# A tower of small transformer layers on eight cores: sign step first on VectorE, expert layer two with its first two pairs in one step, step order laid out anew

**Profiler page.** How to read it: one execution, slowest core, us unless ns; L and a number is a source line. 1 busy time by engine, 2 the same in 40 slices (tenths; PEclk the granted TensorE clock), 3 DMA queues, 4 the chain that set the end, 5 groups by cost and what they waited for, 6 DMA issues and landing times.

```text
span 290.8 us, 5613 instructions; the slowest of 8 cores (288.3 to 290.8 us)
## 1 busy us (share of the span) xinstructions
PE 274.3 (94%) x2011; PEld 134.6 (46%) x2011; DVE 220.8 (76%) x567; ACT 153.2 (53%) x215; POOL 140.5 (48%) x269
## 2 busy tenths in 40 slices
...
DMA packets 4595, 4.10 MB, mean 14 GB/s; under 512 B 3320, under 2 KB 3768, under 8 KB 4440
## 3 DMA queue, kind: packets, MB, share of 16 engines
...
q10 hardware_dynamic: 128, 0.20, 0.3%
...
HBM read 3.12 MB, written 0.52 MB: 13 GB/s over the span
## 4 chain that ended last, share of the span: by engine, by line
PE 77%; DVE 16%; issue 3%; ACT 2%; POOL 1%; POOLq 0%; DVEq 0%; ACTq 0%
PE g_bank L1318 29%; PE c_bank L1487 20%; PE s_bank L1471 14%; PE m_bank L1318 6%; DVE neg_max L1112 4%; PE s_bank L1340 3%; DVE ln_stats L1051 1%; PE s_bank L1318 1%; DVE ln_moments L1054 1%; PE g_bank L1410 1%; PE g_bank L1405 1%; DVE shift L1123 1%; DVE ln_d L1062 1%; POOL x_sign L718 1%; PE g_bank L1457 1%
## 5 line engine op out<-in xcount | busy, mean ns | idle before, releaser
L843 ACT ACTIVATE probs<-s_bank,exp_scale 128x1024 f32<-128x1024 f32 x64 | 71.4, 1115 | 51.2 <-PE s_bank L1471 51.0
L1112 DVE TENSOR_REDUCE neg_max<-m_bank 128x2 f32<-128x1020 f32 x64 | 78.1, 1221 | 23.6 <-PE m_bank L1318 23.1
L1487 PE MATMUL c_bank<-probs,xn 128*64 128x512 f32 (+1 forms) x256 | 65.8, 612 | 0.0
L1471 PE MATMUL s_bank<-z_all,xt 64*128 64x512 f16 x384 | 52.3, 378 | 1.1 <-ACT probs L843 1.1
L710 POOL TENSOR_TENSOR ln_r<-ln_var,minus_half 128x4 f32<-128x4 f32 x16 | 17.3, 1083 | 48.5 <-DVE ln_var L1056 48.5
L726 POOL TENSOR_TENSOR z_all<-z_whole,z_all 128x512 f16<-128x512 f32 x16 | 18.5, 1157 | 32.6 <-ACT z_whole L818 32.5
L1471 PEld LDWEIGHTS s_bank<-z_all,xt 64*128 64x128 f16 x384 | 15.6, 94 | 28.8 <-ACT probs L843 11.9
L1318 PE MATMUL m_bank<-xt,z_all 64*128 64x510 f16 x128 | 24.7, 382 | 2.4 <-DVE neg_max L1112 2.1
L1487 PEld LDWEIGHTS c_bank<-probs,xn 128*64 128x64 f32 (+1 forms) x256 | 14.0, 135 | 26.5 <-issue 25.6
L1340 PE MATMUL s_bank<-idb 128*128 128x128 bf16 x282 | 23.7, 247 | 1.6 <-POOL idb L625 1.6
L1340 PEld LDWEIGHTS s_bank<-idb 128*128 128x128 bf16 x282 | 20.6, 113 | 6.5 <-issue 3.1
...
## 6 DMA issues: line engine op xcount, KB each, us to landing
...
z_all<-shift_rows SPq DMA_DIRECT2D x16, 2.0 KB
sum_rows<-context SPq DMA_DIRECT2D x16, 4.0 KB
...
```

What stands on the lines that cost most here:

```text
L843: a.activation(probs[m % PROBS][:], s_pair[:], ACT.Exp, scale=exp_scale[:, p:p + 1]).then_inc(probs_ready.sem, 1)
L1112: v.tensor_reduce(neg_max[:].rearrange("p (q s t) -> p q s t", q=PAIRS, s=2)[:, p, :, t], m_pair[:, :, 0:T], axis=AX, op=ALU.max, negate=T ...
L1471: last = t_.matmul(s_bank[s], xt1[b % 2][half(s), x_part, columns(j)], z_all[half(s), p, z_part, :], start=n == 0, stop=n == 2, skip_group ...
L1487: last = t_.matmul(c_bank[s * D:(s + 1) * D, :], xn1[b % 2][0:keys, j, :], probs[q % PROBS][0:keys, s, :], start=j == 0, stop=j == NB - 1, ...
```

**Starting point.**

| | before |
|---|---|
| median of 3 runs, us | 293.95 (293.37 to 294.6) |
| span of the profiled execution, slowest core, us | 290.8 (cores: 288.3 to 290.8) |
| TensorE matmul busy | 274.3 us, 94% |
| VectorE busy | 220.8 us, 76% |
| ScalarE busy | 153.2 us, 53% |
| GpSimd busy | 140.5 us, 48% |
| share of the chain that ended last: TensorE, VectorE | 77%, 16% |
| `warm` products (line 1340) | 282, 23.7 us busy |
| ScalarE exponentials (line 843) | 64, 71.4 us busy |
| VectorE maxima (line 1112) | 64, 78.1 us busy |

**Task.**

```python
def reference(x, ...):
    h = _L0_tok_ref(x, ...)                                   # signs of x and of the kernel, width-3 convolution, batch norm
    h = h + _L0_attn_ref(_layernorm(h), Q, K, VO)             # 8 heads, softmax
    h = h + _L0_ffn_ref(_layernorm(h), W1, b1, Wg, bg, Wd, bd)  # 8 experts, the top one
    h = h + _L1_attn_ref(_layernorm(h), Wq, Wk, Wv, Wo)       # causal relu attention
    h = h + _L1_ffn_ref(_layernorm(h), ...)                   # 6 experts, the top two
    return h

# first layer
xq = ste_sign(x)
kq = ste_sign(kernel)
y = conv(xq, kq)                                              # (512, 128) -> (510, 64) for each sequence
...
# last block, all six experts computed for all tokens, E = 6, D = H = 64
h1 = relu(einsum('bsd,edh->bseh', features, expert_w1) + expert_b1)
h2 = relu(einsum('bseh,ehf->bsef', h1, expert_w2) + expert_b2)
expert_out = einsum('bsef,efo->bseo', h2, expert_w3) + expert_b3
```

**Patch.** The tables of all five engines are written anew. In VectorE's table `signs@0` and `kernel_signs@0` now stand ahead of `heads_first`. In TensorE's table `xq@0` stands ahead of `fold_heads`. The second expert layer had three steps for each sequence, each with two products of 64 x 64 weights; now one step (`e2@b.0`) waits for the first two pairs and issues their four products one after another, each in a quarter of the array of its own, and `e2@b.2` stays alone. Banks are still given by pair. ScalarE's steps for the layer are still one for each pair.

```diff
 PE_STEPS = """
-warm@0.52 fold_heads@0.0 xq@0 spread_bn@0 conv@0 xq@1 fold_heads@0.1 warm@0.23 turn_head_peaks@0 conv@1 warm@0.8
-xt1@0 spread_heads@0 turn_wo@0 warm@0.5 z@0.0 warm@0.10 max@0.0 warm@0.19 max@0.1 warm@0.25 max@0.2 z@0.1 warm@0.12
-max@0.3 z@0.2 warm@0.12 max@0.4 warm@0.3 shift@0.0 z@0.3 warm@0.6 max@0.5 fold_model@0 xq@2 scores@0.0 max@0.6
...
-lg@1.2 hid@2 lg@1.3 ctx@3.12 ctx@3.13 scores@3.14 av@1 gate@2 scores@3.15 e1@0.0 y@2.0 ctx@3.14 ctx@3.15 y@2.1 y@2.2
-sums@3 vo@3.0 vo@3.1 y@2.3 vo@3.2 e2@0.0 e1@0.1 vo@3.3 e2@0.1 e1@0.2 xt4@1 warm@0.10 rh@1 e1@1.0 e2@0.2 rl@1 o@0.0
-xt2@3 o@0.1 hid@3 o@0.2 warm@0.16 o@0.3 e2@1.0 warm@0.15 gate@3 e1@1.1 y@3.0 y@3.1 y@3.2 y@3.3 xt3@2 e2@1.1 zl@2
-vl@2 e1@1.2 warm@0.8 lg@2.0 e2@1.2 lg@2.1 lg@2.2 lg@2.3 o@1.0 av@2 xt3@3 o@1.1 o@1.2 zl@3 warm@0.3 vl@3 warm@0.14
-lg@3.0 lg@3.1 warm@0.3 xt4@2 lg@3.2 lg@3.3 rh@2 o@1.3 e1@2.0 rl@2 e1@2.1 e1@2.2 av@3 e2@2.0 e2@2.1 e2@2.2 warm@0.16
-o@2.0 o@2.1 warm@0.3 xt4@3 warm@0.10 rh@3 o@2.2 e1@3.0 o@2.3 rl@3 e1@3.1 e2@3.0 e1@3.2 e2@3.1 e2@3.2 warm@0.9 o@3.0
-o@3.1 o@3.2 o@3.3
+warm@0.38 xq@0 warm@0.16 spread_bn@0 conv@0 warm@0.3 fold_heads@0.0 fold_heads@0.1 warm@0.24 turn_head_peaks@0
+warm@0.6 spread_heads@0 warm@0.16 xt1@0 warm@0.16 z@0.0 warm@0.9 max@0.0 z@0.1 z@0.2 turn_wo@0 max@0.1 z@0.3 warm@0.9
+max@0.2 warm@0.19 max@0.3 warm@0.22 shift@0.0 max@0.4 xq@1 warm@0.14 max@0.5 fold_model@0 scores@0.0 max@0.6 conv@1
+scores@0.1 max@0.7 ctx@0.0 scores@0.2 max@0.8 shift@0.1 ctx@0.1 scores@0.3 max@0.9 ctx@0.2 scores@0.4 ctx@0.3
+turn_weight_peaks@0 max@0.10 scores@0.5 ctx@0.4 max@0.11 scores@0.6 ctx@0.5 shift@0.2 max@0.12 scores@0.7 ctx@0.6
...
+vo@3.1 y@2.3 vo@3.2 vo@3.3 e1@0.0 e1@0.1 e1@0.2 xt4@1 warm@0.9 rh@1 e2@0.0 e2@0.2 e1@1.0 e1@1.1 rl@1 xt2@3 warm@0.9
+hid@3 xt3@2 warm@0.22 o@0.0 o@0.1 warm@0.8 gate@3 y@3.0 zl@2 y@3.1 y@3.2 lg@2.0 y@3.3 e1@1.2 o@0.2 o@0.3 e2@1.0 e2@1.2
+lg@2.1 vl@2 lg@2.2 lg@2.3 o@1.0 av@2 xt3@3 o@1.1 zl@3 o@1.2 vl@3 lg@3.0 warm@0.3 lg@3.1 lg@3.2 lg@3.3 o@1.3 av@3 xt4@2
+warm@0.9 rh@2 e1@2.0 e1@2.1 rl@2 e1@2.2 e2@2.0 e2@2.2 xt4@3 warm@0.9 rh@3 e1@3.0 o@2.0 e1@3.1 o@2.1 o@2.2 rl@3 e1@3.2
+e2@3.0 o@2.3 warm@0.10 e2@3.2 warm@0.10 o@3.0 o@3.1 o@3.2 o@3.3
 """
 DVE_STEPS = """
-heads_first@0.0 signs@0 heads_first@0.1 kernel_signs@0 conv@0 moments1@0 centre1@0 heads_peak@0 parts1@0
-heads_tops@0 conv@1 heads_split@0.0 heads_split@0.1 wo_turned@0 max@0.0 moments1@1 max@0.1 max@0.2 max@0.3 shift@0.0
...
+signs@0 kernel_signs@0 heads_first@0.0 heads_first@0.1 conv@0 moments1@0 heads_peak@0 centre1@0 heads_tops@0 parts1@0
+heads_split@0.0 heads_split@0.1 max@0.0 max@0.1 wo_turned@0 max@0.2 max@0.3 shift@0.0 max@0.4 max@0.5 max@0.6 max@0.7
...
 """
 POOL_STEPS = """
-signs@1 root1@0 root1@1 z_low@0.0 signs@2 z_low@0.1 consts@0 vo_first@0 z_low@0.2 z_low@0.3 z_low@1.0 split_rows@0
...
+root1@0 z_low@0.0 signs@1 z_low@0.1 signs@2 consts@0 z_low@0.2 z_low@0.3 vo_first@0 root1@1 split_weights@0 z_low@1.0
...
 """
...
-              for m in (range(HB) if what == "hid" else [k])]
+              for m in (range(HB) if what == "hid" else range(2) if what == "e2" and k == 0 else [k])]
 
 
 BLOCKS = PAIRS * NB
...
 
             def second_layer(b, k):
-                pe.wait_ge(layer1_in.sem, layer1_in.at(b, k))
-                bank_free("e2", b, k)
-                for s in range(2):
-                    rows_, cols_ = slice(s * D, (s + 1) * D), slice(s * D, (s + 1) * D)
-                    to = slice((1 - s) * D, (2 - s) * D) if k == CROSSED else cols_
-                    last = product(bank("e2", b, k)[to, :], [(e2_w[rows_, k, cols_], e1_t[rows_, k, :])])
-                last.then_inc(layer2_ready.sem, 1)
+
+                both = (0, CROSSED) if k == 0 else (k,)
+                pe.wait_ge(layer1_in.sem, layer1_in.at(b, both[-1]))
+                for p in both:
+                    bank_free("e2", b, p)
+                for p in both:
+                    for s in range(2):
+                        rows_, cols_ = slice(s * D, (s + 1) * D), slice(s * D, (s + 1) * D)
+                        to = slice((1 - s) * D, (2 - s) * D) if p == CROSSED else cols_
+                        last = product(bank("e2", b, p)[to, :], [(e2_w[rows_, p, cols_], e1_t[rows_, p, :])])
+                last.then_inc(layer2_ready.sem, len(both))
 
             def third_layer(b, k):
                 if k == 0:
```

More of the change, by code:

```diff
@@ L89 @@
 PE_STEPS = """
-warm@0.52 fold_heads@0.0 xq@0 spread_bn@0 conv@0 xq@1 fold_heads@0.1 warm@0.23 turn_head_peaks@0 conv@1 warm@0.8
-xt1@0 spread_heads@0 turn_wo@0 warm@0.5 z@0.0 warm@0.10 max@0.0 warm@0.19 max@0.1 warm@0.25 max@0.2 z@0.1 warm@0.12
-max@0.3 z@0.2 warm@0.12 max@0.4 warm@0.3 shift@0.0 z@0.3 warm@0.6 max@0.5 fold_model@0 xq@2 scores@0.0 max@0.6
-scores@0.1 ctx@0.0 max@0.7 scores@0.2 ctx@0.1 max@0.8 shift@0.1 scores@0.3 ctx@0.2 turn_weight_peaks@0 max@0.9
-scores@0.4 ctx@0.3 max@0.10 xt1@1 scores@0.5 max@0.11 ctx@0.4 scores@0.6 max@0.12 shift@0.2 z@1.0 spread_weights@0
@@ L95 @@
[L95 to L109, removed]
@@ L110 @@
-z@3.3 vo@2.1 scores@3.4 max@3.11 ctx@3.2 ctx@3.3 max@3.12 scores@3.5 xt4@0 vo@2.2 max@3.13 scores@3.6 ctx@3.4 rh@0
-shift@3.2 vo@2.3 max@3.14 scores@3.7 xt3@1 rl@0 max@3.15 scores@3.8 ctx@3.5 ctx@3.6 scores@3.9 ctx@3.7 shift@3.3
-zl@1 scores@3.10 ctx@3.8 ctx@3.9 scores@3.11 ctx@3.10 xt2@2 vl@1 lg@1.0 scores@3.12 ctx@3.11 lg@1.1 scores@3.13
-lg@1.2 hid@2 lg@1.3 ctx@3.12 ctx@3.13 scores@3.14 av@1 gate@2 scores@3.15 e1@0.0 y@2.0 ctx@3.14 ctx@3.15 y@2.1 y@2.2
-sums@3 vo@3.0 vo@3.1 y@2.3 vo@3.2 e2@0.0 e1@0.1 vo@3.3 e2@0.1 e1@0.2 xt4@1 warm@0.10 rh@1 e1@1.0 e2@0.2 rl@1 o@0.0
@@ new lines @@
+warm@0.6 spread_heads@0 warm@0.16 xt1@0 warm@0.16 z@0.0 warm@0.9 max@0.0 z@0.1 z@0.2 turn_wo@0 max@0.1 z@0.3 warm@0.9
+max@0.2 warm@0.19 max@0.3 warm@0.22 shift@0.0 max@0.4 xq@1 warm@0.14 max@0.5 fold_model@0 scores@0.0 max@0.6 conv@1
+scores@0.1 max@0.7 ctx@0.0 scores@0.2 max@0.8 shift@0.1 ctx@0.1 scores@0.3 max@0.9 ctx@0.2 scores@0.4 ctx@0.3
+turn_weight_peaks@0 max@0.10 scores@0.5 ctx@0.4 max@0.11 scores@0.6 ctx@0.5 shift@0.2 max@0.12 scores@0.7 ctx@0.6
+max@0.13 scores@0.8 spread_weights@0 ctx@0.7 max@0.14 scores@0.9 xt1@1 ctx@0.8 max@0.15 scores@0.10 z@1.0 ctx@0.9
@@ new lines @@
+z@1.1 max@1.0 shift@0.3 xq@2 scores@0.11 max@1.1 ctx@0.10 scores@0.12 max@1.2 ctx@0.11 scores@0.13 max@1.3 ctx@0.12
+scores@0.14 max@1.4 shift@1.0 z@1.2 z@1.3 scores@0.15 max@1.5 ctx@0.13 ctx@0.14 ctx@0.15 scores@1.0 max@1.6 vo@0.0
+ctx@1.0 sums@0.0 scores@1.1 max@1.7 vo@0.1 scores@1.2 max@1.8 vo@0.2 shift@1.1 conv@2 max@1.9 scores@1.3 vo@0.3
+max@1.10 scores@1.4 ctx@1.1 max@1.11 scores@1.5 ctx@1.2 ctx@1.3 scores@1.6 max@1.12 shift@1.2 ctx@1.4 scores@1.7
+ctx@1.5 xt2@0 scores@1.8 hid@0 max@1.13 ctx@1.6 ctx@1.7 xt1@2 scores@1.9 max@1.14 ctx@1.8 z@2.0 gate@0 max@1.15 y@0.0
@@ new lines @@
+max@2.0 scores@1.10 shift@1.3 y@0.1 scores@1.11 max@2.1 ctx@1.9 ctx@1.10 max@2.2 z@2.1 z@2.2 y@0.2 max@2.3 ctx@1.11
+scores@1.12 max@2.4 y@0.3 shift@2.0 max@2.5 scores@1.13 ctx@1.12 max@2.6 scores@1.14 ctx@1.13 max@2.7 scores@1.15
+z@2.3 ctx@1.14 ctx@1.15 max@2.8 scores@2.0 vo@1.0 vo@1.1 sums@1.0 scores@2.1 max@2.9 ctx@2.0 scores@2.2 max@2.10
+vo@1.2 shift@2.1 xq@3 scores@2.3 max@2.11 vo@1.3 xt3@0 scores@2.4 max@2.12 ctx@2.1 ctx@2.2 ctx@2.3 scores@2.5 max@2.13
+conv@3 zl@0 vl@0 shift@2.2 scores@2.6 ctx@2.4 max@2.14 scores@2.7 ctx@2.5 ctx@2.6 ctx@2.7 xt1@3 scores@2.8 max@2.15
@@ new lines @@
+lg@0.0 z@3.0 z@3.1 scores@2.9 max@3.0 ctx@2.8 xt2@1 lg@0.1 lg@0.2 scores@2.10 max@3.1 lg@0.3 hid@1 av@0 shift@2.3
+scores@2.11 max@3.2 ctx@2.9 ctx@2.10 gate@1 z@3.2 y@1.0 y@1.1 max@3.3 scores@2.12 ctx@2.11 max@3.4 scores@2.13 y@1.2
+scores@2.14 max@3.5 shift@3.0 y@1.3 max@3.6 scores@2.15 ctx@2.12 ctx@2.13 max@3.7 scores@3.0 ctx@2.14 max@3.8
+scores@3.1 ctx@2.15 z@3.3 shift@3.1 xt4@0 max@3.9 scores@3.2 ctx@3.0 ctx@3.1 scores@3.3 sums@2.0 vo@2.0 rh@0 vo@2.1
+scores@3.4 max@3.10 ctx@3.2 ctx@3.3 scores@3.5 max@3.11 xt3@1 vo@2.2 scores@3.6 max@3.12 zl@1 shift@3.2 vo@2.3
@@ new lines @@
+max@3.13 scores@3.7 ctx@3.4 ctx@3.5 max@3.14 scores@3.8 lg@1.0 lg@1.1 rl@0 vl@1 lg@1.2 scores@3.9 ctx@3.6 ctx@3.7
+scores@3.10 max@3.15 ctx@3.8 xt2@2 lg@1.3 scores@3.11 shift@3.3 hid@2 av@1 scores@3.12 ctx@3.9 ctx@3.10 ctx@3.11
+scores@3.13 gate@2 y@2.0 scores@3.14 ctx@3.12 ctx@3.13 scores@3.15 y@2.1 ctx@3.14 ctx@3.15 y@2.2 vo@3.0 sums@3.0
+vo@3.1 y@2.3 vo@3.2 vo@3.3 e1@0.0 e1@0.1 e1@0.2 xt4@1 warm@0.9 rh@1 e2@0.0 e2@0.2 e1@1.0 e1@1.1 rl@1 xt2@3 warm@0.9
+hid@3 xt3@2 warm@0.22 o@0.0 o@0.1 warm@0.8 gate@3 y@3.0 zl@2 y@3.1 y@3.2 lg@2.0 y@3.3 e1@1.2 o@0.2 o@0.3 e2@1.0 e2@1.2
@@ L124 @@
[L124 to L138, removed]
@@ L139 @@
-lg@3.2 lg@3.3 o@1.3 rl@2 route@2 av@3 moments4@3 centre4@3 route_end@2 parts4@3 o@2.0 o@2.1 o@2.2 o@2.3 rl@3 route@3
-route_end@3 o@3.0 o@3.1 o@3.2 o@3.3
+signs@0 kernel_signs@0 heads_first@0.0 heads_first@0.1 conv@0 moments1@0 heads_peak@0 centre1@0 heads_tops@0 parts1@0
```

(19 more changed lines are left out.)

28 lines of the change are left out of this document (20 added, 8 removed).

**After the run.** The changed kernel takes 287.03 us (median of 4 runs, 286.46 to 287.45), against 293.82 us before (median of 4 runs measured with it).

The account below looks back on a forecast made before the run. TensorE was taken to bound the kernel except at the start, where preparation sets the pace. From 293.95 us, 1 us net at the start and 1.8 us in the second expert layer gave about 291.2 us, range 288.8 to 294.8.

Parts of the forecast that it names:

- The start: Up to the first projection: signs first and fold_heads' halves together bring head maxima and first projection 1.5 to 2 us earlier.
- The payback: From 40 us on: second sequence's convolution and turnings move to where TensorE is always busy, giving back about 1 us.
- 1.5 to 2 us for the first projection: At the start: first projection, at 20.15 us before, comes that much earlier as fold_heads' halves run one behind the other.
- The expert layer: Second expert layer, after 222 us: pairs 0 and 1 side by side save 3 us of TensorE's time, counted as 1.8 us.
- the 3 us counted: Second expert layer: 1 us of TensorE's time saved in each of sequences 0, 1 and 3, nothing in sequence 2.
- the price by a share, a half to two thirds: Second expert layer: only this part of TensorE's 3 us counts, given filler warm products and a chain partly through VectorE; 1.8 us.
- The rest of the order as neutral: All other reordering of the lists: taken to neither gain nor lose time.
- The way to the other side: Between 40 and 220 us or in the tail: in-order lists wait anew, losing 2 to 3 us; about 296 us; slower 0.13.

Follow-up runs that it names:

- the new first sequence: Kernel before, with all lists as in the changed kernel through the first sequence's maxima and the old order from there on; 291.55 us, ratio 0.9936.

**Why the forecast went wrong.**

The forecast was 291.2 us (288.8 to 294.8), and 287.03 us was measured, below the range: the direction was right, but 2.75 us less was forecast and 6.8 us less came.

**The main cause of the measured gain** is the start: the first exponential comes 4.9 us earlier (median of the cores 28.8 instead of 33.65 us). Of this, 2.2 us is the first attention projection coming earlier (17.0 instead of 19.3 us), mostly because TensorE runs less of the start at half clock, and 2.6 us is the stretch from there to the first exponential, 1.8 us of it a wait of VectorE for GpSimd that is gone. Of the attention stretch 1.0 us is paid back, and the tail behind the last exponential is 2.9 us shorter, mostly by expert products that now run side by side.

**What bounds the kernel.** The forecast took TensorE as the bound except at the start. The profile page fits that: TensorE is busy 95% of the span.

**The start: about 2 us of gain ahead of the payback forecast, 4.9 us measured. This term failed,** in one part by its mechanism and in the other by being put at nothing. The forecast counted how much earlier the steps could begin, at the same speed. It left out two things that the trace of before showed.

First, TensorE's clock. The profile page of the kernel before has this row of the granted clock:

```profile
PEclk9779999999999999999999999999999999999999
```

Each digit is a slice of 7.3 us. The lower values stand in the second and third slice (7.3 to 21.8 us), not in the first two as the text under the table of the kernel before has it: on all eight cores the clock stood at half for 3.4 or 6.8 us from some point between 9.7 and 12.6 us on. With the changed start half the cores keep the full clock, and reach the first projection at 16.0 to 16.7 instead of 17.8 to 20.2 us. All profiled executions together show how much of the gain is the clock. Three kernels have the old steps up to the first projection (that before, one with only the expert step merged, one with only GpSimd's fills moved), which makes 24 traces of a core; five have the new ones (the changed kernel and four others with its start), which makes 40:

| clock at half in the first 20 us | cores, old start (first projection, median, us) | cores, new start |
|---|---|---|
| never | 1 (17.0) | 18 (16.3) |
| 3.4 us | 5 (17.8) | 9 (17.7) |
| 6.8 us | 17 (19.8) | 13 (19.4) |
| 10.2 us | 1 (20.4) | 0 |

Among cores whose clock fell alike the new start is only 0.1 to 0.7 us earlier. My estimate from this table: of 1.7 us between the two means, 0.4 us would be left had the clock fallen as before. So the forecast's 1.5 to 2 us for the first projection came out near the measured 2.2 us by luck: beginning earlier at the same speed gave little of it, and fewer falls of the clock gave most. Which change in the start keeps the clock up is not shown. Before, TensorE waited about 1.05 us on every core for the second sequence's signs at 9.2 to 11.1 us, and this wait is gone; but in the kernel with only the expert step merged one core had the same wait of 1.05 us and kept the full clock until 29.9 us. The new order does need the signs first: with only these put back behind the first half of the heads' subtraction, the kernel took 291.5 us, 4.4 us more than the changed one, and its first projection came as late as 22.9 us. The Trainium skill ("TensorE: Matmul & The Clock Gate", Part 1) says that the throttled state is the default and that activity releases it. This trace agrees: on core 0 of the changed kernel the first 38 warm products took 4.23 us, 0.11 us each, and its first record of the full clock stands at 7.2 us; on core 3 24 of them later took 1.51 us, 0.06 us each.

Second, a wait between engines: VectorE's first scaling of the shifts took 1.96 us on 8 elements, held until GpSimd's run of instructions had a gap. With only GpSimd's constant fills moved back by one place in the old kernel it took 0.70 us, and the kernel 292.2 us instead of 293.3. The Trainium skill ("SBUF — State Buffer", Who interferes with whom) says that a VectorE scaling in a two-port mode and GpSimd exclude each other for a whole instruction. No run shows in which mode this scaling ran, and the trace shows more than one instruction: the wait outlasted the end of the running one at 29.7 and lasted through five short fills to 30.98. The new order has GpSimd idle at that point, and the scaling took 0.17 us; this is 1.8 of the 2.6 us.

**The payback: 1 us forecast, 1.0 us measured.** The size is right, but its cause is not shown. The forecast put it down to the second sequence's convolution and turnings, which now stand among the first sequence's maxima; yet from the end of the first exponential to the end of the first sequence's last the changed kernel took 33.9 us and the one before 34.7, so nothing was paid back there, and the loss comes in later sequences. Where such work stands matters: with only the start new and that work in one block, VectorE held up the shifts, all was given back, and the time was that of before (ratio 1.0001).

**The expert layer: 1.8 us forecast, 2.9 us for the whole tail measured.** The mechanism was read rightly from the row of three pairs in 2.06 us: neighbouring steps run side by side, and with only the merged step in the old order TensorE was busy 2.6 us less in the tail, against the 3 us counted. What failed is the price by a share, a half to two thirds. It depends on the order around: in the old order the merged step made the kernel slower (294.0 us, ratio 1.0036, TensorE's idle time in the tail up by 3.3 us); in the new one, setting the single steps apart costs 2.6 us of tail (290.1 instead of 286.7 us), 1.4 us of it TensorE's busy time. The rest of the tail's order is worth 0.9 us. And the merging itself gains nothing: with the old single steps side by side the tail is 0.6 us shorter still and the kernel takes 286.7 us. The Trainium skill ("TensorE: Matmul & The Clock Gate", Part 3) says that products in different tiles of the array overlap though they end in order. This trace agrees as to the overlap, also where each pair had a wait of its own: 12 products in 1.93 us, against 1.07 us for 4 alone.

**The rest of the order as neutral.** In sum, from first exponential to the end it is, but for the neighbouring pairs: 256.3 us with the pairs apart in the new order, 256.2 us before. At the start it isn't; there the changed order is the cause.

**The way to the other side** (a list that waits where it did not) did not come about in the change. It did with only the start new, where TensorE waited 2.49 us for VectorE's shifts, and with only the merged step in the old order.

What stays open: what keeps TensorE's clock up in the start, and on which cores; what signs first would bring in the old order; why the old order, behind the new first sequence, loses part of the start's gain (180.4 instead of 179.0 us in the attention stretch, and 177.9 before); whether the merged step or its place made the old order slower; and how much of the 2.6 us for neighbouring pairs is overlap and how much the waits that my placing of the pairs made.
